# A seam without a meeting of the engines, and another order of the six middle passes

**Profiler page.** One profiled execution on the slowest core, in us unless ns is written; L12 is line 12 of the kernel. 1 busy time (PEld: TensorE's weight loads), 2 busy tenths in 40 slices (PEclk: granted clock), 3 DMA queues, 4 the chain that ended last, 5 costly groups with the idle time before them and its releaser, 6 DMA issues.

```text
span 1683.6 us, 43116 instructions
## 1 busy us (share of the span) xinstructions
PE 1522.5 (90%) x14993; PEld 1035.8 (62%) x14993; DVE 1178.2 (70%) x2901; ACT 1241.5 (74%) x3735; POOL 1133.7 (67%) x1124
## 2 busy tenths in 40 slices
PE   3699998999999999999999999999999999989995
PEld 2366665666667566666666666676666666657563
DVE  3766785767876777757777587776778677775663
ACT  1386877867788678876789677896778867788782
POOL 2676775758775697656786577775777659765571
PEclk9999999999999999999999999999999999999998
DMA  4010101110010110101110011110111010110110
GB/s 119 23 30 18 26 11 42 24 26 20 20 36 18 30 23 20 33 14 30 23 36 18 17 30 26 36 24 20 24 23 35 19 26 21 26 27 14 26 27 13
DMA packets 41759, 45.26 MB, mean 27 GB/s; under 512 B 7586, under 2 KB 26572, under 8 KB 41548
## 3 DMA queue, kind: packets, MB, share of 16 engines
q1 hardware_dynamic: 41548, 42.49, 10.6%
HBM read 8.92 MB, written 4.19 MB: 8 GB/s over the span
## 4 chain that ended last, share of the span: by engine, by line
PE 67%; DVE 13%; ACT 8%; issue 6%; POOL 5%; SPq 0%; DMA 0%; POOLq 0%; PEld 0%; PEldq 0%; DVEq 0%; ACTq 0%
PE pQ L672 11%; PE pO L780 6%; PE pS L760 6%; PE pQ L680 6%; PE pM L659 5%; PE pT L767 5%; PE pO L787 5%; PE pM L653 5%; PE pM L646 5%; ACT probs L922 3%; PE pS L750 2%; PE pQ L689 2%; PE pQ L698 2%; POOL probs L1248 2%; DVE rs L1084 2%
## 5 line engine op out<-in xcount | busy, mean ns | idle before, releaser
L1248 POOL TENSOR_TENSOR probs<-probs,rl 128x512 f32<-128x512 f32 x256 | 265.4, 1040 | 207.8 <-DVE rl L1141 206.2
L1243 POOL TENSOR_TENSOR rot<-rot,rs 128x512 f32<-128x512 f32 x256 | 325.4, 1276 | 104.1 <-DVE rs L1084 104.0
L922 ACT ACTIVATE probs<-pS,nmx 128x128 f32<-128x128 f32 x1024 | 362.1, 378 | 18.6 <-DVE nmx L1136 18.0
L1257 POOL TENSOR_TENSOR rot<-rot,rnorm 128x512 f32<-128x512 f32 x256 | 263.8, 1043 | 71.7 <-ACT rnorm L880 69.7
L672 PE MATMUL pQ<-wqkv_s,hT 128*128 128x512 f32 x512 | 266.1, 619 | 12.8 <-ACT hT L832 3.8
L1083 DVE TENSOR_TENSOR rot<-pQ,tab_c 128x512 f32<-128x512 f32 x256 | 175.6, 686 | 74.9 <-ACT sq L874 74.3
L922 ACT ACTIVATION_READ_ACCUMULATOR probs<-pS,nmx 128x1 f32 x1024 | 224.0, 219 | 0.0
L874 ACT ACTIVATE sq<-pQ 128x512 f32<-128x512 f32 x256 | 154.7, 605 | 82.7 <-PE pQ L672 80.9
L1136 DVE TENSOR_REDUCE nmx<-pS 128x4 f32<-128x512 f32 x256 | 171.7, 682 | 58.6 <-PE pS L760 57.1
L832 ACT ACTIVATE probsT<-pT 128x512 f32<-128x512 f32 x256 | 154.5, 604 | 40.6 <-PE pT L767 35.1
L1084 DVE TENSOR_TENSOR rs<-pQ,tab_s 128x512 f32<-128x512 f32 x256 | 174.3, 681 | 0.0
(11 more groups left out here) (132 smaller groups left out, 3017.2 us busy)
## 6 DMA issues: line engine op xcount, KB each, us to landing
v_even<-v_odd SPq DMA_DIRECT2D x224, 128.0 KB, 2.2
xin<-in_L_attn_x_dram SPq DMA_DIRECT2D x17, 256.0 KB, 3.1
out_dram<-outb SPq DMA_DIRECT2D x16, 256.0 KB, 2.5
wqkv_s<-in_L_ffn_wqkv_dram SPq DMA_DIRECT2D x2, 768.0 KB
cst<-const_dram SPq DMA_DIRECT2D x1, 960.0 KB, 4.9
w_s<-in_L_ffn_w_dram SPq DMA_DIRECT2D x2, 341.0 KB
wo_s<-in_L_ffn_wo_dram SPq DMA_DIRECT2D x2, 256.0 KB
w_s<-in_L_ffn_w_dram SPq DMA_DIRECT2D x4, 64.0 KB
```

The source lines that it names most:

```text
L922: last = activation(probs[:, (n - 1) % 2, h, :], pS[:, (n - 1) % 2, h * P:(h + 1) * P], ACT.Exp, bias=nmx[:, (n - 1) % 2, h:h + 1], accum_ ...
L1243: g.tensor_tensor(rot[:, slot, a, :], rot[:, slot, a, :], rs[:, slot, a, :], ALU.add).then_inc(s_rope_add, 1)
L1248: g.tensor_tensor(pair, pair, rl[:, (n - 1) % 2, :].unsqueeze(2).to_broadcast([P, 4, P]), ALU.mult).then_inc(s_p_norm, 1)
L1257: g.tensor_tensor(x, x, scale, ALU.mult).then_inc(s_qk_scale, 1)
```

**Starting point.**

- median of 3 runs: 1684.06 us (1683.1 to 1687.17)
- profiled execution, its own time: 1685.56 us
- its span: 1683.6 us
- mean granted TensorE clock: 0.988
- busy TensorE (matmul): 1522.5 us, 90%
- busy ScalarE / VectorE / GpSimd: 1241.5 us, 74% / 1178.2 us, 70% / 1133.7 us, 67%
- TensorE's share of the chain of waits: 67%

**Computes.**

```python
# block 1, with layer norms around it (x is [16, 512, 128])
dtBC = x @ W_xproj.T                       # 1 + 64 + 64 columns
dt = softplus(dtBC[..., :1] + dt_bias)
y = ssd_minimal_discrete(x * dt, -exp(A_log) * dt, B, C, T) + x * D
...
# block 2, two layers; 8 heads of 64, windows of 64 tokens
def _layer(x, wqkv, qs, ksc, wo, lg, lb, w1, b1, w2, b2):
    h = shift_token(x)
    q, k, v = split(h @ wqkv)
    q, k = rotary_xpos(l2norm(q) * qs, l2norm(k) * ksc)
    o = local_attention(q, k, v)           # own window and the one before
    x = x + o @ wo
    h = layernorm(shift_token(x)) * lg + lb
    a, g = split(h @ w1 + b1)
    return x + (a * gelu(g)) @ w2 + b2
```

**Patch.** The meeting after the first pass is taken out on all five engines, with the drains, the raising of the semaphores and the semaphore `s_section`. `nth` now counts on from the number of steps that the first pass has. `ORDER`, the list that the six middle passes share, is another permutation of the same 754 steps; the lists of the first and the final pass stay. No arithmetic step is added, removed or resized.

```diff
--- before.py
+++ after.py
@@ near the top
-STRIDE = 64
@@ ORDER
 ORDER = [
-    0, 426, 1, 428, 427, 318, 429, 5, 2, 430, 3, 433, 319, 320, 431, 6, 434, 4, 322, 323, 9, 437, 7, 14, 324, 8,
-    10, 438, 435, 15, 325, 445, 432, 439, 19, 11, 326, 16, 12, 327, 449, 446, 20, 450, 13, 17, 18, 447, 23, 328,
-    26, 441, 436, 451, 442, 31, 443, 21, 22, 329, 453, 32, 330, 27, 455, 454, 24, 461, 444, 448, 36, 28, 332,
...
-    737, 722, 734, 311, 741, 306, 726, 308, 312, 313, 421, 309, 739, 738, 743, 314, 744, 740, 745, 422, 746,
-    423, 315, 748, 747, 749, 316, 424, 750, 317, 751, 752, 753, 425, 742,
+    0, 318, 426, 1, 320, 319, 428, 427, 2, 322, 429, 5, 433, 323, 3, 4, 430, 434, 431, 9, 6, 435, 437, 7, 14,
+    324, 438, 325, 10, 15, 326, 445, 439, 16, 446, 19, 432, 8, 327, 11, 449, 447, 12, 328, 450, 17, 451, 441,
+    13, 18, 20, 442, 26, 23, 453, 455, 21, 31, 330, 440, 27, 436, 444, 329, 454, 24, 461, 32, 443, 22, 33, 462,
+    460, 463, 331, 448, 28, 464, 34, 29, 334, 332, 36, 25, 465, 469, 37, 30, 38, 466, 35, 39, 470, 467, 471, 48,
...
+    734, 737, 305, 306, 741, 739, 307, 308, 311, 312, 743, 309, 738, 740, 748, 726, 313, 749, 746, 423, 742,
+    747, 744, 314, 745, 750, 752, 315, 316, 751, 248, 317, 753, 249,
 ]
...
-        s_section = semaphore("s_section")
...
                 if self.first:
                     return max(k, 0)
                 per_pass = sum(s[0] == name for s in PASS)
-                return self.section * per_pass + (STRIDE - per_pass + k)
+                ahead = sum(s[0] == name for s in FIRST)
+                return ahead + (self.section - 1) * per_pass + k
 
             def so_far(self, name):
 
                 return self.nth(name, sum(s[0] == name for s in self.listed[:self.at]))
-
-            def rest(self, name):
-
-                return STRIDE - sum(s[0] == name for s in self.listed)
 
             def next_link(self):
@@ SyncE
-                if count.first:
-
-                    sp.wait_ge(s_v_shift, 16 * count.so_far("v_shift"))
-                    sp.wait_ge(s_v_next, 16 * count.so_far("v_next"))
-                    sp.sem_inc(s_v_shift, 16 * count.rest("v_shift"))
-                    sp.sem_inc(s_v_next, 16 * count.rest("v_next"))
-                    sp.drain()
-                    sp.drain().then_inc(s_section, 1)
-
-                    sp.wait_ge(s_section, 5)
-
@@ TensorE
-                if count.first:
-
-                    pe.drain()
-                    pe.sem_inc(s_turn_x, count.rest("turn_x"))
-                    pe.sem_inc(s_turn_h, count.rest("turn_h"))
-                    pe.sem_inc(s_turn_hn, count.rest("turn_hn"))
...
-                    pe.sem_inc(s_wo, count.rest("wo"))
-                    pe.drain().then_inc(s_section, 1)
-
-                    pe.wait_ge(s_section, 5)
-
@@ the same on ScalarE, VectorE and GpSimd, for instance
-                if count.first:
-
-                    pool.drain()
-                    pool.sem_inc(s_ln_rstd, count.rest("ln_rstd"))
-                    pool.sem_inc(s_sn_apply, count.rest("sn_apply"))
-                    pool.sem_inc(s_x1_copy, count.rest("x1_copy"))
-                    pool.sem_inc(s_resid_bias, count.rest("resid_bias"))
-                    pool.sem_inc(s_rope_add, count.rest("rope_add"))
-                    pool.sem_inc(s_p_norm, count.rest("p_norm"))
-                    pool.sem_inc(s_qk_scale, count.rest("qk_scale"))
-                    pool.drain().then_inc(s_section, 1)
-
-                    pool.wait_ge(s_section, 5)
-
             pool.wait_ge(s_setup, 1)
```

More of the change, by code:

```diff
@@ L934, in section @@
                 act.sem_inc(s_act_chain, CHAIN - count.links)
-                if count.first:
[L937 to L948, removed]
-                    act.sem_inc(s_tok_evac, count.rest("tok_evac"))
-                    act.sem_inc(s_dt_log, count.rest("dt_log"))
-                    act.sem_inc(s_seg_exp, count.rest("seg_exp"))
-                    act.sem_inc(s_exp, count.rest("exp"))
-                    act.sem_inc(s_p_evac, count.rest("p_evac"))
-                    act.sem_inc(s_o_evac, count.rest("o_evac"))
-                    act.drain().then_inc(s_section, 1)
-                    act.wait_ge(s_section, 5)
             act.wait_ge(s_tables, N_TABLES)
@@ L1151, in section @@
                 dve.sem_inc(s_dve_chain, CHAIN - count.links)
-                if count.first:
-                    dve.drain()
-                    dve.sem_inc(s_shift_hi, count.rest("shift_hi"))
-                    dve.sem_inc(s_x_hi, count.rest("x_hi"))
-                    dve.sem_inc(s_ln_stats, count.rest("ln_stats"))
-                    dve.sem_inc(s_ln_apply, count.rest("ln_apply"))
-                    dve.sem_inc(s_sn_stats, count.rest("sn_stats"))
-                    dve.sem_inc(s_gate, count.rest("gate"))
-                    dve.sem_inc(s_resid, count.rest("resid"))
-                    dve.sem_inc(s_qk_sum, count.rest("qk_sum"))
-                    dve.sem_inc(s_rope, count.rest("rope"))
-                    dve.sem_inc(s_ct_evac, count.rest("ct_evac"))
-                    dve.sem_inc(s_dt_abs, count.rest("dt_abs"))
-                    dve.sem_inc(s_decay, count.rest("decay"))
-                    dve.sem_inc(s_mt, count.rest("mt"))
-                    dve.sem_inc(s_y_skip, count.rest("y_skip"))
-                    dve.sem_inc(s_y_off, count.rest("y_off"))
-                    dve.sem_inc(s_smax, count.rest("smax"))
-                    dve.sem_inc(s_p_rl, count.rest("p_rl"))
-                    dve.sem_inc(s_wo_add, count.rest("wo_add"))
-                    dve.drain().then_inc(s_section, 1)
-                    dve.wait_ge(s_section, 5)
             for z in range(2):
```

**Outcome.** Change in run time: -0.19%.

The changed kernel takes 1682.2 us (median), the kernel before 1684.46 us in the same comparison. The ratio is 0.9981, 95% interval 0.9972 to 0.9990: faster by 2 to 5 us, less than half of what was forecast. One of the twelve runs of the first experiment took 1942.23 us in a slower state (mean granted clock 0.757) and is left out of its ratio.

A forecast was written before the change was run, and what follows sets the result against it. The prediction took the kernel as a software pipeline bounded by TensorE, with all engines in an order fixed beforehand. Its sum was 1684 - 6.5 (meeting removed) - 4 (new order) = 1673.5 us, range 1660 to 1683 us.

The forecast's parts named there:

- the seam: Between first pass and next: without the meeting, PE no longer runs empty and restarts at lower clock; saves 6.5 us (4 to 8).
- another 4 us for the order: Six middle passes: the new ORDER saves about 0.7 us a pass, 4 us in all.
- a gain of 0.7 us a pass from the new order: Each middle pass: some 0.3 us from more pairings of tiled steps, as much again from moved waits.
- the weak term: The new order's saving in six middle passes, 4 us in all, an estimate that could have either sign.
- Tiled steps side by side: Middle passes: a few more pairings avoid changes from tiled to full-width steps, some 0.3 us a pass.
- 16 more pairs as the limit: In a middle pass: up to 16 more pairings of tiled steps would save at most 1.9 us.
- The price of 0.12 us a pairing: TensorE, tiled to full-width change: last small matmul followed after 0.24 us where pitch is 0.12 us, so about 0.12 us.
- The strongest way to the other side: Middle passes: PE waits 2 us more each, e.g. for the scan's last norm on GpSimd; 1689.5 us; slower given 0.09.

The follow-up runs named there:

- the first experiment: Changed kernel with the ORDER of the kernel before, so only the meeting is taken out: 1681.52 us against 1684.08 us, ratio 0.9977.

**Why the prediction was too high on the gain.**

**Main cause.** The change is two changes of opposite sign. Taking the meeting out saves time: alone it brought 1684.08 us down to 1681.52 us (ratio 0.9977, 95% interval 0.9966 to 0.9988). The new order costs time: with the meeting kept it took 1686.02 us (1.0017, 1.0008 to 1.0026). Together they are worth 0.9981 (0.9972 to 0.9990), 1682.2 us. With the meeting gone the loss by the order is too small for the timed runs to show (0.9981 against 0.9977). The forecast of 1673.5 us had taken 6.5 us for the seam and another 4 us for the order.

**The step that failed: a gain of 0.7 us a pass from the new order.** It was called the weak term, and it had the wrong sign. With no lowered clock a pass takes 199.85 to 200.06 us in the old order and 200.33 to 200.45 us in the new one, 0.3 to 0.6 us more. Two parts make that up. From the kernel before to the changed one TensorE's time outside its marked waits fell from 187.7 to 186.5 us a pass, and its marked waits rose from 12.2 to 13.9 us. The larger part of the rise is one new wait of 1.60 us: a PV step (the attention's product of probabilities and values) waits for a residual add that stands on VectorE behind the last step of the output norm. Before, that PV step had no wait marked, and another one waited 0.54 us for such an add, so the net is 1.1 us. The step before and after:

```profile
470.13 0.34 PE L780 MATMUL pO<-probsT,v_even 128*64 128x64 f32 x4
```

```profile
466.36 0.34 PE L764 MATMUL pO<-probsT,v_even 128*64 128x64 f32 x4 [1.60 <-DVE xres L1082]
```

With that one step and its store, copy and load put at the end of the pass, and no meeting, the kernel took 1669.21 us (0.9915 of the kernel before, 0.9902 to 0.9927), and a pass 198.7 us. So the new order is not bad as a whole. Apart from this placement it is 1.2 to 1.4 us a pass better than the old one, which is more than the forecast had given it. The placement takes 1.7 us back. The four steps were moved together, so that it is the norm's step and not the copy or the transfers rests on the waits: those that went are for VectorE.

**Tiled steps side by side.** Two kinds of steps, scores and PV, run TensorE in tiles, and the prediction expected about 0.3 us a pass from placing more of them next to each other. It put 16 more pairs as the limit; a pass has 16 steps of each kind and had 4 pairs, so 12 more is the limit. There are no more: scores and PV steps stand next to each other 3 times in a pass and stood so 4 times before, and the changes between tiled and full-width steps, counted in the lists, went from 56 to 58 (a few scan matmuls with 64 rows or columns count as full width here). The price of 0.12 us a pairing was also read at the wrong place. In the timeline of the kernel before four transposes take 0.44 us ahead of another full-width step and 0.53 us ahead of scores, and 0.50 us behind a PV step:

```profile
725.41 0.60 PE L698 MATMUL pQ<-cst,rot 128*128 128x128 f32 x4
725.85 0.60 PE L689 MATMUL pQ<-cst,rot 128*128 128x128 f32 x4
...
729.96 0.60 PE L767 MATMUL pT<-cst,probs 128*128 128x128 f32 x4
730.49 0.41 PE L750 MATMUL pS<-masks_h,ident_h 64*64 64x512 bf16 x4
```

The PV step itself takes 1.08 us from its start to the start of the next step whether scores or a full-width step follow, so the 0.12 us read behind it would not be saved by putting scores there. What a pairing does save is the longer transposes on either side, 0.09 + 0.06 = 0.15 us, close to 0.12 us by luck, and one pairing less is nothing beside the waits. The Trainium skill ("TensorEngine Tiling (Array Packing)", Key Properties) says that changing the tiling mode drains TensorE. The trace agrees as far as it shows the price: the PV step (128*64) pays behind it ahead of scores (64*64) just as ahead of a full-width step.

**The seam: right mechanism, size too large.** The hole between the first pass and the next was put at 6.5 us, by comparing the full-clock work in four slices of 5 us (12.67 us) with the rate of the middle passes (0.936). The way from the last projection to the first transpose of `xnew` in the next pass shrank from 6.93 us to 2.20 us with only the meeting taken out, and to 2.70 us with the new order too. The first middle pass lost 0.3 to 0.5 us of low-clock time too (200.38 us, then 200.06 us without the meeting, 199.85 us in a later pass). That is about 5 us in the traces, and 2.0 to 5.7 us in the timed runs with only the meeting taken out. What was missed is that the head of every pass is thinner than its mean. With no meeting the same four slices hold 17.30 us of work in the old order and 16.97 us in the new one, and not 0.936 times 20 = 18.7 us, since TensorE waits there in every pass: in the old order 1.52 us for `hM`, the shifted input of the MLP, and in the new one for the first softmax:

```profile
282.11 0.65 PE L751 MATMUL pT<-cst,probs 128*128 128x128 f32 x4 [1.74 <-POOL probs L1155]
```

By that yardstick the seam is (17.30 - 12.67) / 0.936 = 4.9 us in the old order and (16.97 - 12.67) / 0.936 = 4.6 us in the new one.

**The strongest way to the other side**, as the prediction called it, was a new wait of 2 us in each pass, which would have given 1689.5 us. A new wait came, 1.60 us, but at another place, so that the likeness is luck. The one named, the transpose of the output of the scan's last norm, does not occur: in the timeline after, GpSimd ends that norm at 476.72, and the transpose starts at 476.98 with no idle time marked ahead of it.

**Left open.** A lowered clock (granted 0.50, the level of 1.2 GHz) shows up in some middle passes and not in others of the same execution, and costs such a pass 1.1 to 1.9 us (before: 201.48 against 199.85 us). In the old order it begins near 57 us into a pass in the executions profiled, once near 6 us, and in the new one near 6 to 7 us, each time behind waits of 0.9 to 1.9 us. The kernel with the norm moved keeps the wait at the head (1.84 us) and shows no lowered clock in its middle passes. One profile of it is too little to say that it never does. So how much of a timed difference between two kernels is the clock is not known. Of the 1.2 us a pass outside the marked waits, the timelines show where they lie: from the start of each step to the next, less marked waits, the projections for q, k and v (`pQ<-wqkv_s,hT`) take 46.4 us of a pass in the old order and 44.8 us in the new one, and the other steps together give 0.3 us back. Why they pass more quickly was not tested.

**To carry to other kernels.**

- A change of order that every pass shares is priced wait by wait on the engine that sets the pace, and one bad neighbour can outweigh the rest: here a step with slack, 2.82 us long on VectorE and 3.5 us with the step behind it, stood between a short add and the buffer that TensorE wanted. Look for the long steps that nobody waits for, and see which short step with a waiting reader stands behind them.
- For what a barrier costs, compare with the same point of a pass that has no barrier, not with the mean rate.
- Before giving a gain to "steps put side by side", count the pairs in both lists, and read the price at both ends of a step.

**What the runs showed of the hardware.**

The last step of the output norm, four instructions of 128x128 fp32 from SBUF to SBUF on VectorE, has no fixed length. Means of one instruction over a whole execution (total, mean in ns): the output norm before; in the changed kernel, and below it there the MLP norm, which reads PSUM; the output norm in the kernel with the norm late:

```profile
L1036 DVE TENSOR_SCALAR outb<-xres,mv,rstd 128x128 f32<-128x128 f32 x64 | 40.3, 690 | 1.7 <-POOL rstd L1206 1.5
```

```profile
L968 DVE TENSOR_SCALAR outb<-xres,mv,rstd 128x128 f32<-128x128 f32 x64 | 38.2, 658 | 1.5 <-POOL rstd L1113 1.5
L968 DVE TENSOR_SCALAR hn<-pM,mv,rstd 128x128 f32<-128x128 f32 x128 | 43.5, 401 | 7.9 <-POOL rstd L1113 7.7
```

```profile
L978 DVE TENSOR_SCALAR outb<-xres,mv,rstd 128x128 f32<-128x128 f32 x64 | 32.8, 572 | 1.5 <-POOL rstd L1123 1.5
```

Single groups of four took 3.50 us (before), 2.82 us (changed kernel) and 1.81 us (norm late). By the timelines 3.2, 2.5 and 1.2 us of that ran beside additions and multiplications of 128x512 on GpSimd, so the longer the overlap, the longer the group. The Trainium skill ("SBUF — State Buffer", SBUF: two separate sides) says that VectorE and GpSimd share a pair of ports, and that a VectorE operation in a mode that takes two ports, or with two inputs in that memory, and a GpSimd operation shut each other out: whichever starts first holds the pair for the whole instruction, and the other blocks. The trace fits that, but it does not show in which mode these instructions ran, and no run here took GpSimd's work away, so it is not shown. What is shown is that the length depends on the placement, so that the length seen in one order is no safe price for another.
